# A five-stage transformer kernel: joined stage ends, regrouped embedding, unpadded attention heads, and the mixer's products moved between VectorE and GpSimd

## The edit

Nearly everything outside the two expert loops is rewritten.

- Layernorm is no phase of its own any more: the phase before takes the row statistics as it adds its result, the phase after normalises. The doubled layernorm is taken from one set of statistics. Tables of ScalarE are loaded ahead; TensorE runs matmuls of no use (`keep_busy`) where it would idle.
- Embedding: text comes in four groups between six chunks of patches and weights; TensorE multiplies chunk by chunk; ScalarE takes |normalised| and VectorE folds maxima by halving. The first expert weights are issued in the attention phase.
- Attention: heads unpadded (three weight blocks instead of six); keys are multiplied by a mask of head rows; ScalarE copies the values.
- Mixer: rotation and products go from GpSimd to VectorE; running sums are scanned already divided; GpSimd gets the divisor's refinement and the sum of squares; readout comes in the chunk loop as matmuls over 64 rows, ScalarE copies it to SBUF, and the norm is applied after it; the output product stands behind the loop.
- The store goes out per tile of 124 rows as each is added, and the last phase has no clearing of semaphores.

Embedding and layernorm (cut; `size_of` names the tile that holds the magnitudes):

```diff
+    def keep_busy(self, pe, count, bank=7):
+
+        unit = self.ident[:, :].bitcast(BF16)
+        for _ in range(count):
+            pe.matmul(self.PS[:, bank, 0:256], unit[:, 0:128], unit[:, :], start=True, stop=True)
...
+                def pixels(c):
+                    sp.dma_start(emb[:, c, :], a["emb"][:, c, :]).then_inc(chunk_in[c], 16)
+
+                for g in TEXT[:-1]:
+                    text(g)
+                    pixels(2 * g)
+                    pixels(2 * g + 1)
+                sp.dma_start(bp[:, :], a["tok_b"]).then_inc(fixed_in, 16)
+                text(TEXT[-1])
+                sp.dma_start(k.ident[:, :], a["c_ident"]).then_inc(unit_in, 16)
                 for q in range(B):
                     for row, p, t, n in rows_of(q * L + NP_, NTXT):
...
+                spread_of(0)
+                scale_of(0)
+                spread_of(1)
+                scale_of(1)
+                largest(0)
+                spread_of(2)
+                scale_of(2)
+                largest(1)
+                spread_of(3)
+                scale_of(3)
+                largest(2)
+                spread_of(IMAGE)
+                scale_of(IMAGE)
+                largest(3)
+                spread_of(OWN)
+                largest_weight(0, 128)
+                scale_of(OWN)
+                for t in range(NTILE):
+                    v.tensor_scalar(xt[:, t, :], row_of(NST + t), mv[0:TP, NST + t, 0:1], rs[0:TP, NST + t:NST + t + 1],
+                                    ALU.subtract, ALU.mult).then_inc(xt_ready, 1)
+                largest(IMAGE)
+                largest_weight(1, D1)
                 v.wait_ge(turned, 1)
-                v.tensor_reduce(k.gmax[:, 0:1], k.PS[:, 4, 0:2 * TTP + 128], X, ALU.max)
-                v.tensor_reduce(k.gmax[0:D1, 1:2], k.PS[0:D1, 5, 0:2 * TTP + 128], X, ALU.max)
+                v.tensor_reduce(k.gmax[:, 0:1], k.PS[:, 4, 0:TTP + 128], X, ALU.max)
+                v.tensor_reduce(k.gmax[0:D1, 1:2], k.PS[0:D1, 5, 0:TTP + 128], X, ALU.max)
...
+                for c in range(KC):
+                    pe.wait_ge(chunk_in[c], 16)
+                    for m in range(NPT):
+                        pe.matmul(k.PS[:, m, 0:D], xp[:, c, m * 128:(m + 1) * 128], wp[:, c, :], start=(c == 0), stop=False)
+                pe.wait_ge(fixed_in, 16)
                 for m in range(NPT):
-                    for c in range(KC):
-                        pe.matmul(k.PS[:, m, 0:D], xp[:, c, m * 128:(m + 1) * 128], wp[:, c, :],
-                                  start=(c == 0), stop=False)
                     pe.matmul(k.PS[:, m, 0:D], k.ones_row[:, :], bp[:, :], start=False, stop=True).then_inc(mm, 1)
...
+                def sizes(g):
+
+                    lo, hi, p = groups[g]
+                    act.wait_ge(rs_ready[g], 1)
+                    for x in range(lo, hi):
+                        at = x - lo if g == IMAGE else x
+                        act.activation(size_of(g, slice(at, at + 1))[:, 0, :], tok[0:p, x, :], ACT.Abs,
+                                       scale=rs[0:p, x:x + 1], bias=nb[0:p, x:x + 1]).then_inc(normed[g], 1)
 
                 act.preload_act_table(ACT.Sqrt)
...
+    def tensor(self, pe):
+        k = self.k
+        for j in range(NTILE):
+            pe.wait_ge(self.xt_ready, j + 1)
+            pe.transpose(k.PS[:, 0, j * TP:(j + 1) * TP], self.xt[:, j, 0:128], k.ident[0:TP, 0:TP])
+            ins = pe.transpose(k.PS[0:D1, 1, j * TP:(j + 1) * TP], self.xt[:, j, 128:D], k.ident[0:TP, 0:TP])
+        ins.then_inc(self.turned, 1)
+        k.keep_busy(pe, 5)
+        self.done(pe)
...
```

Attention and experts (cut):

```diff
+                    v.wait_ge(s["k_mm" if c < 2 else "r_mm"], 1)
+                    for j in range(4):
+                        ins = v.tensor_scalar(kbd[ROWS[c], c, :, j, :], keys_of(c), share_of(c, j), None, ALU.mult)
                     ins.then_inc(s["k_ev_v"], 1)
...
+                def keep_k():
+                    act.wait_ge(s["k_mm"], 1)
+                    for j in range(4):
+                        ins = act.activation(kbd[ROWS[0], 0, :, j, :], keys_of(0), ACT.Copy, scale=share_of(0, j))
                     ins.then_inc(s["k_ev_a"], 1)
+
+                def keep_v(u):
+                    act.wait_ge(s["v_mm"], 2 * (u // 2 + 1))
+                    act.activation(vo[:, u, :, 0:HD], values_of(u).rearrange("p (h d) -> p h d", d=HD), ACT.Copy).then_inc(s["v_ev"], 1)
...
+                block_of(0)
+                block_of(1)
+                if smooth:
+                    pe.wait_ge(s["smoothed"], 4)
+                block_of(2)
...
+                    if n >= NU - 3:
+                        k.keep_busy(pe, 3, SB[0])
...
+                if out is not None:
+                    for j in (0, 2):
+                        sp.wait_ge(y_added, (n_exp - 1) * TPG + j + 1)
+                        sp.dma_start(out[:, j, :], k.H[:, j * D:(j + 1) * D]).then_inc(k.stored, 16)
+                    sp.wait_ge(k.stored, 16 * TPG)
...
+                        if n == n_exp * IC - 1:
+                            ins.then_inc(tile_mm, 1)
+                    if n < n_exp * IC - 1:
+                        ins.then_inc(down_mm, 1)
...
+                if out is None:
+                    k.keep_busy(pe, 18, GATE[1])
...
```

Mixer (cut; `after(e, sem, n)` waits for n on the semaphore if n is positive):

```diff
-
-                    n0, q0 = divmod(3 * n + q - len(RO), 3)
-                    if n0 >= 0:
-                        pe.wait_ge(*((s["y_ready"], 2 * n0 + 1), (s["th_ready"], 2 * n0 + 1), (s["y_ready"], 2 * n0 + 2))[q0])
-                    hd = heads_of(c)[i]
-                    pe.matmul(k.PS[:, RO[(3 * n + q) % len(RO)], 0:GT], wr[:, hd, q * 128:(q + 1) * 128], f[:, hd, :],
-                              start=True, stop=True).then_inc(s["ro_mm"], 1)
...
+                        pe.wait_ge(s["h_ready"], c + 1)
+                    after(pe, "kept", n - 1)
+                    if q == 2:
+
+                        for half in range(2):
+                            at = slice(half * EX + 128, half * EX + EX)
+                            for part in range(2):
+                                for i in range(2):
+                                    rows = slice(64 * i, 64 * i + 64)
+                                    ins = pe.matmul(k.PS[rows, RO[n % 2] + half, 0:GT], wr[rows, c, part, at],
+                                                    f[rows, c % 3, part, :], start=(part == 0), stop=(part == 1))
+                                    if half == 1 and part == 1:
+                                        ins.then_inc(s["ro_mm"], 1)
+                        return
+                    for part in range(2):
+                        for i in range(2):
+                            rows = slice(64 * i, 64 * i + 64)
+                            ins = pe.matmul(k.PS[:, RO[n % 2] + i, 0:GT], wr[rows, c, part, q * EX:q * EX + 128],
+                                            f[rows, c % 3, part, :], start=(part == 0), stop=(part == 1))
+                            if part == 1:
+                                ins.then_inc(s["ro_mm"], 1)
...
+                def out_product(n, j):
+
+                    c, q = divmod(n, 3)
+                    if n == 0 and j == 0:
+                        pe.wait_ge(s["run_v"], 2 * NKC)
+                    pe.wait_ge(s["y_ready"], 2 * c + (1, 1, 2)[q])
+                    t = slice(j * TP, (j + 1) * TP)
+                    y = yg[:, c, q, t] if q < 2 else gr[:, c, t]
+
+                    return pe.matmul(out_tile(j), y, wo[:, n, :], start=(n == 0 and j != 1), stop=(n == NWO - 1 and j != 0))
...
+                k.keep_busy(pe, 8)
+                for n in range(NWO - 6):
...
+                        out_product(n, j)
+                for j in range(TPG):
+                    for n in range(NWO - 6, NWO):
+                        ins = out_product(n, j)
+                    ins.then_inc(s["tile_mm"], 1)
...
+                def keep(c, q):
+
+                    n = 3 * c + q
+                    act.wait_ge(s["ro_mm"], 2 * n + 2)
+                    if q < 2:
+                        act.activation((zz, yg)[q][:, c, :, :], read_out(n), ACT.Copy).then_inc(s["kept"], 1)
+                        return
+                    act.activation(dr[:, c, :, :], read_out(n), ACT.Copy).then_inc(s["kept"], 1)
+
+                def tanh(c):
+                    act.wait_ge(s["gs_ready"], 2 * c + 1)
+                    act.activation(yg[:, c, :, :], yg[:, c, :, :], ACT.Tanh, scale=0.5).then_inc(s["th_ready"], 1)
+                    act.wait_ge(s["gs_ready"], 2 * c + 2)
+                    act.activation(gr[:, c, :], gr[:, c, :], ACT.Tanh, scale=0.5).then_inc(s["th_ready"], 1)
...
+                def rotate(c):
+
+                    v.wait_ge(s["trig_ready"], c + 1)
+                    v.wait_ge(s["aw_ready"], c + 1)
+                    v.tensor_tensor(cs[:, c % 2, :, :], cs[:, c % 2, :, :], zw[:, :, :], ALU.mult).then_inc(s["rot_ready"], 1)
...
                     v.wait_ge(s["rot_ready"], c + 1)
```

(171 more changed lines are left out.)

1262 lines of the change are left out of this document (707 added, 555 removed).

## What the kernel has to compute

```python
h = tok(x)                                  # 16x16 patches @ W + b
h = concatenate([h, txt], axis=1)
h = h + L0_attn(layernorm(h))   # max |x| per channel over ALL 32 sequences sets a smoothing
h = h + L0_ffn(layernorm(h))    # 8 routed (top 2) + 2 shared SwiGLU experts
h = h + L1_attn(layernorm(h))   # the mixer:
#   z = silu(causal_conv4(x @ W_in)); p_w = softplus(score) * decay
#   phi = k / (1 + |k|) * theta;  re, im = k * p_w * cos(phi), ... * sin(phi)
#   s = cumsum(re, im) / cumsum(p_w); match with q; times silu(x @ W_gate); RMS norm
#   y = val * sigmoid(gate) of (norm @ W_readout);  y @ W_out
h = h + L1_ffn(layernorm(h))    # layernorm, 12-head attention, layernorm, 8 GELU experts
```

## Where the time went without the edit

| stretch, us from the start | what runs | length, us | mean TensorE clock |
|---|---|---|---|
| 0 to 51 | embedding, first layernorm | 51 | 0.88 |
| 51 to 60 | smoothing of the first attention | 9 | 0.50 |
| 60 to 69 | its queries, keys, values | 9 | 0.87 |
| 69 to 99 | its twelve units | 30 | 0.85 |
| 99 to 110 | layernorm and router | 11 | 0.66 |
| 110 to 250 | first experts | 140 | 1.00 |
| 250 to 260 | layernorm, first convolution | 10 | 0.68 |
| 260 to 291 | mixer, front | 31 | 0.78 |
| 291 to 372 | mixer, chunks | 81 | 0.71 |
| 372 to 379 | mixer, norm | 7 | 0.50 |
| 379 to 419 | mixer, readout and output | 40 | 0.99 |
| 419 to 431 | two layernorms | 12 | 0.58 |
| 431 to 441 | queries, keys, values of the second attention | 10 | 0.83 |
| 441 to 468 | its twelve units | 27 | 0.88 |
| 468 to 482 | layernorm and router | 14 | 0.62 |
| 482 to 559 | second experts | 77 | 1.00 |
| 559 to 566 | store | 7 | 0.63 |

### One profiled run, no edit

How to read it: one execution, slowest core, us unless ns; L and a number is a source line. 1 busy time by engine, 2 the same in 40 slices (tenths; PEclk the granted TensorE clock), 3 DMA queues, 4 the chain that set the end, 5 groups by cost and what they waited for, 6 DMA issues and landing times. The chain is left out here.

```text
span 566.5 us, 7841 instructions; the slowest of 8 cores (559.1 to 566.5 us)
## 1 busy us (share of the span) xinstructions
PE 434.0 (77%) x2707; PEld 316.9 (56%) x2707; DVE 323.7 (57%) x707; ACT 243.4 (43%) x493; POOL 190.0 (34%) x146
## 2 busy tenths in 40 slices
PE   0651899699999999968264466269958996999994
PEld 0530578477777777754132233137744784788883
DVE  4684383465555555555679999933342834544442
ACT  5013353544444444435865323142324444656662
POOL 2000870001445556970124455342000821035430
PEclk9985796799999999998768676659986986999997
DMA  7499200005899976000000000000025600154700
GB/s 206 110 241 255 44 1 2 1 1 154 255 318 295 284 185 154 2 2 1 0 0 0 0 2 0 0 0 1 0 83 130 165 2 6 47 138 113 191 2 21
DMA packets 26995, 48.31 MB, mean 85 GB/s; under 512 B 3711, under 2 KB 19956, under 8 KB 26476
## 3 DMA queue, kind: packets, MB, share of 16 engines
q1 hardware_dynamic: 26956, 47.81, 31.7%
HBM read 47.47 MB, written 0.29 MB: 84 GB/s over the span
## 5 line engine op out<-in xcount | busy, mean ns | idle before, releaser
L998 DVE TENSOR_TENSOR ex_lo<-PS,ex_hi 128x372 bf16<-128x372 f32 x108 | 58.9, 545 | 70.8 <-ACT ex_hi L964 70.2
L662 POOL TENSOR_TENSOR ex_ul<-ex_f 128x1536 bf16<-128x1536 f32 (+1 forms) x18 | 39.2, 2177 | 161.1 <-DMA ex_fd<-ex_down_dram 155.2
L925 PE MATMUL PS<-ex_fd,ex_hi 128*124 128x192 bf16 x324 | 80.6, 249 | 1.2 <-DVE ex_lo L998 1.2
L927 PE MATMUL PS<-ex_fd,ex_lo 128*124 128x192 bf16 x324 | 80.0, 247 | 0.0
L926 PE MATMUL PS<-ex_dl,ex_hi 128*124 128x192 bf16 x324 | 78.9, 244 | 0.0
L964 ACT ACTIVATE ex_hi<-PS 128x372 bf16<-128x372 f32 x108 | 51.9, 481 | 38.5 <-DVE PS L984 37.0
L904 PE MATMUL PS<-ex_xh,ex_f 128*128 128x372 bf16 x168 | 54.4, 324 | 0.8 <-DVE ex_lo L998 0.8
L907 PE MATMUL PS<-ex_xr,ex_f 128*128 128x372 bf16 x168 | 54.6, 325 | 0.0
L906 PE MATMUL PS<-ex_xh,ex_ul 128*128 128x372 bf16 x168 | 54.6, 325 | 0.0
L905 PE MATMUL PS<-ex_xl,ex_f 128*128 128x372 bf16 x168 | 54.5, 324 | 0.0
L908 PE MATMUL PS<-ex_xr,ex_rl 128*128 128x372 bf16 x168 | 54.4, 324 | 0.0
(11 more groups left out here) (241 smaller groups left out, 906.0 us busy)
## 6 DMA issues: line engine op xcount, KB each, us to landing
ex_f<-ex_up_dram SPq DMA_DIRECT2D x28, 384.0 KB, 9.3
ex_fd<-ex_down_dram SPq DMA_DIRECT2D x18, 576.0 KB, 12.0
ex_f<-ex_up_dram SPq DMA_DIRECT2D x10, 768.0 KB, 7.5
ex_f<-ex_up_dram SPq DMA_DIRECT2D x16, 192.0 KB, 4.8
mm_wr<-mm_wr_dram SPq DMA_DIRECT2D x1, 2304.0 KB, 16.8
at_w<-at_w_dram SPq DMA_DIRECT2D x4, 480.0 KB, 4.4
tok<-txt_dram SPq DMA_DIRECT2D x2, 924.0 KB, 10.3
mm_wo<-mm_wo_dram SPq DMA_DIRECT2D x1, 1728.0 KB, 18.8
```

The costliest lines, as they stand in the source:

```text
L662: po.tensor_tensor(self.ul[:, h, :], self.f0[:, h, :], self.high(self.f0, h, every), ALU.subtract)
L925: pe.matmul(y, hi[:, c % NB, t], dh, start=(c == 0 and j != 1), stop=False)
L927: ins = pe.matmul(y, lo[:, c % NB, t], dh, start=False, stop=(c == IC - 1 and j != 0))
L998: v.tensor_tensor(lo[:, c % NB, :], up_bank(n), hi[:, c % NB, :], ALU.subtract).then_inc(lo_ready, 1)
```

## Expected

Outside the untouched expert loops, chains of small steps behind barriers, and VectorE in the mixer's chunks, were taken to bound the kernel; gains 48 + 14 + 4 + 6 + 16 + 3 = 91 us gave 478, forecast as 482, range 455 to 515.

## On the chip

Faster: a run takes 18.7% less time than it did.

The changed kernel takes 462.04 us (median of four runs, 460.57 to 463.7) beside 567.59 (566.54 to 570.62) on the same chip: ratio 0.8134, 95% interval 0.8089 to 0.818, 105.6 us less. The profiled execution took 460.57 us; its slowest core, core 2, spans 458.8. Runs more than 1.5% above the fastest of their kernel, or with one die (four of the eight cores) longer at a lower clock, are left out of the medians and ratios in this document.

The account below looks back on a forecast made before the run.

Parts of the forecast that it names:

- smoothing: Smoothing stage: loses table loads and weight maxima, a gain of about 4 us.
- expert loops: The two expert loops, 217 us with TensorE at full clock, are not touched.
- store: Store at the kernel's end: saves about 3 us.
- VectorE bounds the chunks, and GpSimd's products slow it: Mixer chunks: with products on VectorE a chunk takes about 8.5 us against 13.5, all chunks some 52 instead of 81.
- Readout hides in the loop, and the norm vanishes: Mixer: readout moves into the chunk loop, the norm's 7 us mostly vanish, readout and output shrink from 40 to about 22.
- The mixer gains about 48: Whole mixer, chunks, norm, readout and output together: about 48 us gained.
- Three blocks instead of six save about 3 in each attention: Both attentions: three blocks instead of six save about 3 us each, entered as 6 in the sum.
- About 4 at each joint: Four joints, 47 us together: each loses a barrier, a table load and the statistics, about 4 us each, 16 in all.
- The embedding: Embedding and layernorm: bounded by 4 MB of loads at about 200 GB/s and a 14 us tail, 37 us instead of 51.
- Such gains seldom come whole: Whole kernel: reason given for forecasting 482 us where the summed gains gave 478.
- The other side: Mixer loop: half-clock 64-row matmuls and ScalarE's copies hold it to 120 us; kernel 575 us; slower by over 1%: 0.03.

## Looking back

### Why the prediction was right in direction and 20 us too slow

The forecast was 482 us with a range of 455 to 515; the kernel takes 462.04. The main cause of the 105.6 us is the mixer, where 59 us went between its first convolution tap and the next layernorm's root (160.6 to 101.5 us), mostly in two ways. VectorE, which sets the length of the chunks, has less to do in each: the chunks fell from 81.0 to 49.65 us. And TensorE's readout now runs beside the chunks instead of after them: with the readout alone put behind the chunk loop again, the changed kernel took 493.41 us, 31.4 more, the loop became no shorter, and TensorE stood idle for 20 of 46.8 us of it. The two come to 63 us, while the chunks and what follows them fell by 54: in its new form the readout costs TensorE 33 us instead of 24.

A root is the square root by which a norm ends its sums, and a joint is what lies between two stages. By stretches between like events in the two profiled executions (spans 566.5 and 458.8 us on the slowest cores, 107.7 apart; medians of the eight cores 561.2 and 457.6):

| stretch | forecast gain, us | measured, slowest cores | measured, medians of 8 cores |
|---|---|---|---|
| embedding, first layernorm | 14 | 16.9 | 14.5 |
| smoothing | 4 | 2.9 | 2.9 |
| two attentions, first query copy to last output copy | 6 | 16.8 | 13.9 |
| joints around them and the experts | 16 | 11.3 | 11.8 |
| expert loops | 0 | -2.0 | -0.5 |
| mixer, ahead of the chunks | not in the sum | 5.4 | 5.6 |
| mixer, chunks | 29 | 31.3 | 30.5 |
| mixer, norm to the next layernorm | 7 + 18 = 25 | 22.4 | 23.1 |
| store | 3 | 2.6 | 2.5 |

- **VectorE bounds the chunks, and GpSimd's products slow it: right.** The forecast was some 8.5 us a chunk (its terms add up to 7.6 to 8.1); 49.65 us over six is 8.3. In the kernel before, a match took 2.0 us beside a GpSimd product and 0.53 without; in all 4.5 of 12.5 us of a chunk were such waits. With the three products moved to VectorE and nothing else changed, the chunk stage fell from 81.0 to 74.1 us, though VectorE had more to do, and the kernel took 562.34 us instead of 568.1. Ten useless GpSimd products put into the changed kernel cost 13 us, about all of it in VectorE's own operations. So of the 31.3 us in the chunks 6 to 7 come from moving the products. The other 24 came with the rest of the rewrite: by the trace, VectorE's own steps in a chunk went from 11.0 us to 7.4 (8.5 in two of the six), since one step and most of two others left it and the rest are fewer and wider, which is some 20 us in six chunks; and four blocks of convolution taps (7 us) moved ahead of the loop. That is an account from the rows, which comes to more than the 24; no run took its parts apart.
- **Readout hides in the loop, and the norm vanishes: right.** As matmuls over 64 rows it costs TensorE more than before (some 33 us instead of 24), but most of it lies where TensorE would wait.
- **"The mixer gains about 48": low by 11.** Its own parts, 29 for the chunks, 7 for the norm and 18 for readout and output, add up to 54, and these stretches measured 53.7. The text gave 6 away without a reason, and left the mixer's front out, which shortened by 5.4 us.
- **"Three blocks instead of six save about 3 in each attention": low by 8 to 11.** From the first copy of the queries to the last copy of an output each attention took 35.8 us on the slowest core of the kernel before and 27.4 to 27.5 on that of the changed one (on the other seven cores the second went from 33.0 to 27.5). On the slowest cores 4.5 and 5.1 us of that lie ahead of the first exponential, where the dropped blocks were computed; the units behind it gained 3.9 and 3.2, for which the forecast had no term. Taking out the idle matmuls gave back 1.4 and 1.5 us. What the rest owes to the unpadded heads and what to the moved copies was not isolated.
- **The clock was not priced.** The forecast named no gain from the matmuls that keep TensorE busy. Without them the changed kernel took 474.01 us at a mean granted clock of 0.92 instead of 0.975: 11 to 12 us, in the smoothing, the attentions, the joints and the mixer's two ends, none of it in the chunks. Without them smoothing, attentions and joints would have gained 18 us by the medians instead of 29, and fallen short of the 26 forecast.
- **"About 4 at each joint": too much, 11.3 us in all instead of 16.** The first one got longer. From the layernorm's root to the experts' first gate it went from 9.3 to 12.4 us, since the expert weights now arrive early and GpSimd splits them while VectorE splits the layernorm's result: steps of 0.55 us took 2.8 and 3.0. Holding GpSimd back there brought this to 7.1 us and the kernel nothing (463.61 us), because the same collision then hit the router's steps behind it.
- **The embedding: right.** The forecast was loads at about 200 GB/s and a tail of 14 us. In the changed kernel the loads fill the first 24 us at 181 to 253 GB/s, and 12 us follow. Its own numbers, 4 MB at that rate and 14 us, make 34 us and not the 37 that it wrote; the median core takes 36.1. The slowest cores' 16.9 us is in part their spread, 4.7 us over the cores of the kernel before.
- **"Such gains seldom come whole": the wrong way.** The discount from 478 to 482 had no row behind it, and the sum of 91 was itself too low: the mixer was low by 11 and the attentions by 8 to 11, and the joints hid 4 to 5 of that. That 462 lies inside the range is owed to its width, 7 us from its lower end.
- **The other side, 64-row matmuls at over 1 us each, sixteen a chunk, that hold the loop for 120 us, fell.** The trace shows each of the sixteen as two of 0.49 us, one per 0.17 us; a chunk's readout takes TensorE 5.5 us, and the loop takes 50.

Not settled: the gains of embedding and attention, which are read from the traces and not isolated, apart from the idle matmuls' part of the attention; and how the fewer steps of VectorE share the chunks' gain.

### What to carry to other kernels

Where one engine sets the length of a loop and another runs behind it, look for that other engine's idle time in the loop, and move its work there even in a form that costs it more. Look at an operation's mean time by shape: the same shape at 0.53 and 1.15 us can be a collision, so see what GpSimd does just then, and moving work off a "free" engine can shorten the busy one; but a collision that is only shifted in time comes back at the next step with the same kind of operands. Add a forecast's parts as they stand, and discount none without a row that says so. Before a difference of 2 us in one stage is put down to an edit, see how far the cores of one execution lie apart there.

### What the runs showed of the hardware that was not expected

- An f32 VectorE operation with two inputs in SBUF that starts while a GpSimd operation runs ends only after that one: 0.4 us after it at 372 columns (0.53 became 2.0 us), 0.8 us after it at 744 (0.93 became 2.5), and within 0.05 us of it at 124x24 elements (0.18 became 2.67). In the rows at hand the price is so set by what is left of the GpSimd operation, and small steps pay it too. One that had started first was not lengthened: in the changed kernel a rotation of 744 columns began 0.08 us before a GpSimd sum and took its 0.93 us, and the sum of 372 columns took 1.68 us where such GpSimd operations take 0.97 elsewhere.
- With an input in PSUM no such wait shows: VectorE's scan kept its 918 ns with GpSimd loaded, and a subtraction of 372 columns its 0.55 us inside a GpSimd operation of 2.11 us.
- Matmuls over 64 rows came one per 0.17 us where those over 128 rows and the same 372 columns came one per 0.35 (23.9 us for 69), each 0.49 long, and exchanging the order of the halves changed nothing (463.04 beside 462.04 us). Whether that is overlap of the two halves from further ahead or shorter occupation by each stays open. The Trainium skill, TensorEngine Tiling (Array Packing), section Key Properties, says that different tiles can execute in parallel; the rate agrees with it, and no run here shows that the two halves are what it comes from.
- 189 matmuls of no use, 26 us of TensorE's time, gave 11 to 12 us back, at the stretches where TensorE waits in between (granted clock in the kernel before 0.50 in a smoothing and 0.58 to 0.68 in the joints, in the changed one 0.83 to 1.00). In the chunks, which VectorE bounds, they gave nothing.
